# Own banks for the first k and v products, and redrawn places, in a decoder layer on one core

**Profile.** The page is one execution under the profiler, slowest core; times in us unless marked ns, Lnnn a source line. Parts: engine busy times, 40 slices in busy tenths (PEclk is TensorE's granted clock), DMA queues, the critical chain, the costliest instruction groups (busy, mean ns, idle before and its releaser), DMA issues. The chain is left out here.

```text
span 608.6 us, 17220 instructions
## 1 busy us (share of the span) xinstructions
PE 573.3 (94%) x6780; PEld 411.7 (68%) x6780; DVE 445.2 (73%) x1504; ACT 404.2 (66%) x520; POOL 314.0 (52%) x199
## 2 busy tenths in 40 slices
PE   7988889999999999999999999999999989899994
PEld 3534646777677767787687867786687756676664
DVE  2646678667887789788787888789878887276456
ACT  3326566876579665976589566975588657966661
POOL 6446425464357535754456445834566436255553
PEclk9998989999999999999999999999999999999998
DMA  5940120001100120003000220003000110000000
GB/s 114 265 128 20 30 80 11 21 13 29 46 22 2 46 72 11 13 3 91 29 20 3 57 64 20 3 18 102 2 22 3 34 57 4 3 19 1 2 18 18
DMA packets 31607, 23.08 MB, mean 38 GB/s; under 512 B 2808, under 2 KB 30216, under 8 KB 31528
## 3 DMA queue, kind: packets, MB, share of 16 engines
q1 hardware_dynamic: 30089, 20.78, 11.5%
q0 software_dynamic: 352, 0.43, 0.5%
q10 hardware_dynamic: 1087, 0.77, 0.5%
HBM read 13.90 MB, written 5.46 MB: 32 GB/s over the span
## 5 line engine op out<-in xcount | busy, mean ns | idle before, releaser
L554 POOL TENSOR_TENSOR gl<-g,gh 128x1024 f16<-128x1024 f32 x96 | 204.1, 2135 | 172.4 <-ACT gh L712 105.8
L723 ACT ACTIVATE g<-ps,b 128x512 f32<-128x512 f32 x256 | 168.6, 686 | 88.7 <-PE ps L1010 87.3
L1379 DVE SCALAR_TENSOR_TENSOR acc<-ps,cw,acc 128x128 f32<-128x128 f32 x448 | 126.0, 345 | 65.9 <-PE ps L1031 49.3
L1029 PE MATMUL ps<-w2h,gh 128*128 128x128 f16 x768 | 133.6, 219 | 1.9 <-DVE acc L1379 1.5
L1031 PE MATMUL ps<-w2h,gl 128*128 128x128 f16 x768 | 133.4, 219 | 0.0
L1030 PE MATMUL ps<-w2l,gh 128*128 128x128 f16 x768 | 133.4, 219 | 0.0
L1008 PE MATMUL ps<-x2h,w1h 128*128 128x512 f16 x256 | 98.1, 383 | 4.5 <-ACT g L723 4.5
L1009 PE MATMUL ps<-x2l,w1h 128*128 128x512 f16 x256 | 97.4, 380 | 0.0
L1010 PE MATMUL ps<-x2h,w1l 128*128 128x512 f16 x256 | 97.3, 380 | 0.0
L1029 PEld LDWEIGHTS ps<-w2h,gh 128*128 128x128 f16 x768 | 75.1, 98 | 18.1 <-issue 10.8
L1030 PEld LDWEIGHTS ps<-w2l,gh 128*128 128x128 f16 x768 | 75.1, 98 | 5.4 <-issue 1.6
(11 more groups left out here) (190 smaller groups left out, 893.6 us busy)
## 6 DMA issues: line engine op xcount, KB each, us to landing
q_rep<-q_parts SPq DMA_DIRECT2D x24, 128.0 KB
x<-in_x SPq DMA_DIRECT2D x8, 256.0 KB, 3.3
q_swap<-q SPq DMA_DIRECT2D x16, 128.0 KB, 2.1
w_stage<-in_L_ffn_w SPq DMA_DIRECT2D x1, 2048.0 KB, 9.9
q_parts<-qx SPq DMA_DIRECT2D x16, 128.0 KB, 2.1
k_rep<-k_parts SPq DMA_DIRECT2D x24, 77.0 KB
out<-fin SPq DMA_DIRECT2D x7, 256.0 KB, 2.4
g<-in_L_ffn_w SPq DMA_DIRECT2D x6, 256.0 KB, 5.5
```

The costliest lines, as they stand in the source:

```text
L554: pool.tensor_tensor(gl[:, j % SPLIT_RING, :, :], g32[:, e % RING, :, :], gh[:, j % SPLIT_RING, :, :], ALU.subtract).then_inc(s["lo"], 1)
L723: act.activation(g32[:, e % RING, h, :], bH[:, h, :], ACT.Gelu, bias=b1[:, e, h:h + 1], scale=1.0 / WS).then_inc(s["gelu"], 1)
L1029: pe.matmul(o, ghb, w2h[:, j, h, :], start=(h == 0), stop=False)
L1379: m = dve.scalar_tensor_tensor(out=(acc_all if e == E - 1 else acc)[:, b, :], in0=second_bank(f, e)[:, b * P:(b + 1) * P], scalar=cw[:, b, ...
```

**Timings so far.**

| what | value |
|---|---|
| median of 3 runs | 613.41 us (612.04 to 615.21) |
| the profiled execution's own time | 610.56 us |
| its span | 608.6 us |
| TensorE busy (PE) | 573.3 us, 94% |
| VectorE busy (DVE) | 445.2 us, 73% |
| ScalarE busy (ACT) | 404.2 us, 66% |
| GpSimd busy (POOL) | 314.0 us, 52% |
| mean granted clock of TensorE | 0.991 |

**Task.**

```python
# 1: linear attention, 16 heads of 8 channels
q = gelu(x @ Wq.T + bq) + 0.21
k = gelu(x @ Wk.T + bk) + 0.21
v = x @ Wv.T + bv
z = 1.0 / (einsum('bhnd,bhd->bhn', qh, kh.mean(axis=2)) + 1e-06)
kv = einsum('bhnd,bhne->bhde', rope(k) * scale, vh * scale)
out = einsum('bhnd,bhde->bhne', rope(q), kv) * z[..., None]
x = layernorm(x + (layernorm(out + x) * gamma + beta))
# 2: cross attention over the context, softmax of 16 heads
x = layernorm(x + (softmax(Q @ K.T / sqrt(8)) @ V) @ Wo + bo)
# 3: 16 experts of 128 -> 256 -> 128; a token takes the sum of its best 4, weighted
x = layernorm(x + sum(c[e] * (gelu(x @ w1[e] + b1[e]) @ w2[e] + b2[e])))
```

**Patch.** The k and v products of a group come in two halves (kv01 and kv23), which both used bE. In groups 0 and 1 they now get banks by a new function: group 0 uses bY and half of bH, group 1 uses bE and the same half of bH; a half in another bank than bE doesn't wait for the readers of bE. The first expert's products, which use bH, wait for those halves. All tables of places are redrawn, and the numbers of fillers (PE_FILL0 and PE_FILL1) too: 143 fillers become 110. The tables of ScalarE and GpSimd not shown here are redrawn in the same manner.

```diff
-PE_AT = dict(x_t=3, q=7, kv01=8, kv23=22, k_mean=28, kv=32, den=35, out=36, cx_t=43, v1=46, x1_t=54, k=54,
-             q_x=63, scores=(8, 8, 10, 12, 13, 14, 20, 20), max_t=26, scores_t=(29, 35, 39, 40), values=(39, 40,
-             42, 42), wo=55, x2_t=62, logits=0, c_t=57, b2=62, first=3, next=0, second=0, u_t=(43, 45), ao_t=49)
-ACT_AT = dict(x_t=3, q=5, kv23=25, cx_t=42, x1_t=54, k=55, q_x=63, max_t=27, scores_t=(32, 38, 39, 40), x2_t=62,
-              weights=0, c_t=61, gelu=1, high=3, u=(40, 45), ao_t=52)
-DVE_AT = dict(high=3, q=23, kv01=17, kv23=22, k_rot=26, k_mean=26, kv=31, den=33, out=33, norm1=37, norm2=41,
-              x1=49, v1=47, k=57, q_x=63, scores=(5, 8, 9, 11, 15, 16, 20, 20), max=22, pairs=(42, 47), wo=55,
-              x2=59, x2_t=61, logits=0, weights=3, cw=11, b2=61, combine=0, finish=51, q_sin=31, sums=31, xl=1,
-              cw_hl=42)
-POOL_AT = dict(x_beta=31, k_rot=22, q_rot=23, res=34, norm1=39, norm2=41, x1=21, x2=57, finish=27, low=2)
...
-PE_FIRST = dict(x_t=0, q=14, kv01=21, cx_t=26, kv23=40, v1=46, k=52, k_mean=51, kv=52, den=56, out=58, x1_t=58,
+PE_AT = dict(x_t=0, q=2, kv01=9, kv23=12, k_mean=21, kv=30, den=35, out=36, cx_t=43, v1=45, x1_t=54, k=52,
+             q_x=63, scores=(8, 8, 9, 10, 14, 14, 17, 19), max_t=21, scores_t=(28, 33, 38, 40), values=(38, 39,
+             41, 41), wo=53, x2_t=63, logits=0, c_t=55, b2=58, first=1, next=0, second=0, u_t=(42, 46), ao_t=50)
+ACT_AT = dict(x_t=1, q=8, kv23=15, cx_t=43, x1_t=57, k=55, q_x=63, max_t=25, scores_t=(30, 38, 39, 41), x2_t=63,
+              weights=5, c_t=56, gelu=2, high=3, u=(40, 45), ao_t=50)
+DVE_AT = dict(high=3, q=20, kv01=11, kv23=12, k_rot=24, k_mean=25, kv=29, den=35, out=36, norm1=37, norm2=41,
+              x1=50, v1=47, k=55, q_x=62, scores=(6, 6, 11, 12, 13, 14, 18, 18), max=19, pairs=(43, 47), wo=55,
+              x2=57, x2_t=63, logits=1, weights=1, cw=12, b2=59, combine=0, finish=51, q_sin=26, sums=38, xl=0,
+              cw_hl=35)
+POOL_AT = dict(x_beta=11, k_rot=15, q_rot=15, res=26, norm1=37, norm2=43, x1=38, x2=55, finish=53, low=2)
...
+PE_FIRST = dict(x_t=14, q=31, kv01=35, cx_t=16, kv23=38, v1=51, k=58, k_mean=38, kv=46, den=55, out=63, x1_t=63,
                 q_x=63)
-PE_EARLY = dict(scores=(0, 0, 4, 5, 5, 5, 5, 5), max_t=7, scores_t=(9, 14, 21, 30), values=(17, 30, 32, 36),
-                u_t=(39, 47), ao_t=51, wo=54, x2_t=63)
-PE_ONE = dict(x_t=0, q=0, kv01=0, kv23=1, k_mean=6, kv=12, den=18, out=23, cx_t=35, v1=51, k=53, x1_t=63,
-              q_x=63)
-PE_ZERO = dict(x_t=0, q=1, kv01=6, kv23=9, k_mean=26, kv=29, den=30, out=31, cx_t=39, v1=44, x1_t=51, k=56,
-               q_x=63, scores=(4, 5, 6, 8, 13, 13, 19, 20), max_t=23, scores_t=(27, 29, 34, 36), values=(33, 35,
-               38, 39), wo=50, x2_t=63, logits=0, c_t=48, b2=52, first=2, next=0, second=2, u_t=(40, 45),
-               ao_t=47)
...
-DVE_FIRST = dict(q=4, kv01=0, kv23=5, v1=31, k_rot=8, k_mean=33, q_sin=11, k=53, kv=41, den=43, out=44,
-                 norm1=57, norm2=57, x1=60, q_x=61, xl=0)
-DVE_EARLY = dict(scores=(0, 0, 0, 0, 0, 0, 0, 9), max=12, pairs=(26, 27), wo=55, x2=61, x2_t=63)
-DVE_ONE = dict(q=0, kv01=0, kv23=6, k_rot=14, k_mean=14, q_sin=16, kv=16, den=20, out=24, norm1=24, v1=34,
-               norm2=26, k=38, x1=35, q_x=62, xl=0)
...
-POOL_FIRST = dict(x_beta=49, k_rot=0, q_rot=2, res=41, norm1=54, norm2=55)
...
+PE_EARLY = dict(scores=(0, 0, 0, 0, 0, 0, 0, 0), max_t=1, scores_t=(5, 8, 19, 26), values=(11, 23, 28, 34),
+                u_t=(38, 39), ao_t=48, wo=61, x2_t=63)
+PE_ONE = dict(x_t=0, q=0, kv01=1, kv23=2, k_mean=6, kv=8, den=18, out=19, cx_t=32, v1=36, k=45, x1_t=62, q_x=63)
+PE_ZERO = dict(x_t=0, q=10, kv01=12, kv23=15, k_mean=21, kv=29, den=30, out=31, cx_t=46, v1=48, x1_t=59, k=56,
+               q_x=63, scores=(4, 5, 8, 9, 11, 12, 13, 15), max_t=20, scores_t=(24, 29, 33, 38), values=(32, 34,
+               45, 47), wo=55, x2_t=63, logits=3, c_t=50, b2=58, first=0, next=0, second=1, u_t=(47, 49),
+               ao_t=53)
...
+DVE_FIRST = dict(q=7, kv01=11, kv23=8, v1=31, k_rot=12, k_mean=15, q_sin=17, k=42, kv=22, den=36, out=39,
+                 norm1=39, norm2=43, x1=47, q_x=63, xl=0)
+DVE_EARLY = dict(scores=(2, 2, 4, 4, 5, 5, 6, 6), max=9, pairs=(44, 47), wo=53, x2=53, x2_t=60)
+DVE_ONE = dict(q=11, kv01=15, kv23=14, k_rot=15, k_mean=15, q_sin=16, kv=17, den=17, out=21, norm1=27, v1=33,
+               norm2=32, k=52, x1=53, q_x=56, xl=0)
...
+POOL_FIRST = dict(x_beta=11, k_rot=7, q_rot=13, res=13, norm1=29, norm2=49)
...
-PE_FILL0 = dict(q=2, kv01=12, kv23=5, k_mean=1, kv=1, den=2, out=0, v1=6, k=0, x1_t=42, q_x=3)
-PE_FILL1 = dict(q=19, kv01=4, kv23=4, scores=0, max_t=0, scores_t=20, kv=2, den=0, out=0, k_mean=7, values=25,
-                wo=2, q_x=1, x2_t=6, v1=3, x1_t=1, u_t=31)
...
-HIGH_W = (44, 56, 67, 68, 68, 76, 122)
-LOW_W = (76, 78, 80, 80, 92, 96, 124)
-SCALE_W = (119,)
-ROWS_W = (17, 59)
+PE_FILL0 = dict(q=2, kv01=0, kv23=0, k_mean=7, kv=0, den=0, out=0, v1=0, k=0, x1_t=44, q_x=4)
+PE_FILL1 = dict(q=21, kv01=0, kv23=0, scores=0, max_t=0, scores_t=12, kv=5, den=0, out=0, k_mean=0, values=16,
+                wo=4, q_x=4, x2_t=6, v1=0, x1_t=1, u_t=30)
...
+HIGH_W = (30, 56, 60, 67, 73, 79, 125)
+LOW_W = (77, 78, 83, 89, 90, 104, 127)
+SCALE_W = (17,)
+ROWS_W = (13, 48)
...
@@ -307,6 +306,12 @@
         def values_bank(g):
 
             return bY if first_group(g) else bE
+
+        def keys_bank(a, j):
+
+            if isinstance(a, int) and a < 2:
+                return ((bY, bE)[a], bH[:, 1, :])[j]
+            return bE
 
         def min_groups(n):
 
@@ -798,12 +803,13 @@
                 for j in range(2):
                     if p == at[("kv01", "kv23")[j]]:
                         fill(("kv01", "kv23")[j])
-                        if j == 0:
-                            since(pe, "qg", a + 1)
-                        else:
-                            since(pe, "v", 2 * a + 1)
+                        if keys_bank(a, j) is bE:
+                            if j == 0:
+                                since(pe, "qg", a + 1)
+                            else:
+                                since(pe, "v", 2 * a + 1)
                         for b in range(2):
-                            o, tok = bE[:, b * 2 * P:(b + 1) * 2 * P], slice((2 * j + b) * P, (2 * j + b + 1) * P)
+                            o, tok = keys_bank(a, j)[:, b * 2 * P:(b + 1) * 2 * P], slice((2 * j + b) * P, (2 * j + b + 1) * P)
                             pe.matmul(o, xh[:, tok], wkvh[:, :, :], start=True, stop=False)
                             pe.matmul(o, xh[:, tok], wkvl[:, :, :], start=False, stop=False)
                             m = pe.matmul(o, xl[:, tok], wkvh[:, :, :], start=False, stop=True)
@@ -1001,6 +1007,8 @@
                 n = E * f + e
                 if e == 0:
                     since(pe, "x2l", f + 1)
+                    if first_group(f):
+                        since(pe, "v", 4)
                 for h in range(HALF):
 
                     since(pe, "gelu", HALF * (n - 1) + h + 1)
@@ -1150,7 +1158,7 @@
                         if j == 0:
                             dve.wait_ge(s["ld_wide"], 16 * 2)
                             since(dve, "kv_p", a)
-                        both = bE.rearrange("p (b i n) -> p b i n", b=2, i=2)
+                        both = keys_bank(a, j).rearrange("p (b i n) -> p b i n", b=2, i=2)
                         for i, (to, name) in enumerate(((kb, "kb"), (v, "v"))):
                             dve.scalar_tensor_tensor(out=to[:, 2 * j:2 * j + 2, :], in0=both[:, :, i, :], scalar=1.0 / WS,
                                                      in1=wide_b(wide[:, i, :], 2), op0=ALU.mult, op1=ALU.add).then_inc(s[name], 1)
```

More of the change, by code:

```diff
@@ L121 @@
-POOL_FIRST = dict(x_beta=49, k_rot=0, q_rot=2, res=41, norm1=54, norm2=55)
-POOL_EARLY = dict(x1=8, x2=53)
-POOL_ONE = dict(x_beta=37, k_rot=29, q_rot=36, res=36, norm1=40, norm2=51)
-POOL_ZERO = dict(x_beta=20, k_rot=21, q_rot=23, res=23, norm1=23, norm2=34, x1=0, x2=57, finish=16, low=2)
-FILL_START = 17
-PE_FILL0 = dict(q=2, kv01=12, kv23=5, k_mean=1, kv=1, den=2, out=0, v1=6, k=0, x1_t=42, q_x=3)
-PE_FILL1 = dict(q=19, kv01=4, kv23=4, scores=0, max_t=0, scores_t=20, kv=2, den=0, out=0, k_mean=7, values=25,
-                wo=2, q_x=1, x2_t=6, v1=3, x1_t=1, u_t=31)
@@ new lines @@
+ACT_FIRST = dict(x_t=0, q=3, cx_t=15, kv23=3, k=27, x1_t=36, q_x=44)
+ACT_EARLY = dict(max_t=18, scores_t=(30, 34, 34, 43), u=(42, 44), ao_t=56, x2_t=63)
+ACT_ONE = dict(x_t=0, q=15, kv23=20, cx_t=44, k=51, x1_t=61, q_x=61)
+ACT_ZERO = dict(x_t=0, q=10, kv23=18, cx_t=44, x1_t=61, k=59, q_x=63, max_t=19, scores_t=(26, 27, 32, 43),
+                x2_t=63, weights=11, c_t=49, gelu=0, high=3, u=(40, 46), ao_t=54)
+DVE_FIRST = dict(q=7, kv01=11, kv23=8, v1=31, k_rot=12, k_mean=15, q_sin=17, k=42, kv=22, den=36, out=39,
+                 norm1=39, norm2=43, x1=47, q_x=63, xl=0)
@@ new lines @@
```

(15 more changed lines are left out.)

**After the run.** Change in run time: -1.4%.

The changed kernel takes 604.36 us (602.29 to 604.49, four runs) against 613.6 us before: a ratio of 0.9857, 95% interval 0.9825 to 0.9889, so 1.4% or about 9.2 us less. The two profiled executions differ by less, 610.56 and 604.33 us (spans 608.6 and 602.2), since the one of before lies 3 us under its median.

What follows compares the result with a forecast made beforehand. TensorE was taken to bound the repeating groups, counted as even, so the gain had to come from the lead-in: four steps, together 6.4 us, some lost where x_beta and kx stand on the path, giving 607 us, between 600 and 614.

Steps and rivals of the forecast that it cites:

- the repeating groups have little idle time to win, so I take them as even: Repeating groups: TensorE is busy 64.26 us in a stretch of 65 us, so no gain or loss was counted there.
- four steps of the lead-in, 6.4 us: Lead-in, first 87 us: four steps on the path to the first FFN product, together 6.4 us, some of it lost.
- k and v of group 0, about 2 us: Lead-in, group 0: k and v products follow q at once without twelve fillers ahead; last half near 15 us, not 17.5.
- conversions behind the maxima and the transposes of the maxima, 3.2 us: Lead-in: group 1's conversions go behind VectorE's score maxima, 1.5 us; transposes no longer wait behind fillers and a product, 1.7 us.
- the q product behind the first FFN product, 1.2 us: Lead-in's end: group 2's q product, 86.18 to 87.41 us at low clock, now comes after the first FFN product: about 1.2 us.
- The strongest way to the other side: Repeating groups: GpSimd's later power makes new waits, 1.5 us in each of seven, 10.5 us lost; slower by over 0.5%: 0.13.
- the first three steps: Lead-in: group 0's k and v, about 2 us; group 1's conversions, about 1.5 us; transposes of the maxima, 1.7 us.

**Why the prediction's direction held and its main step failed.**

The prediction was 607 us, 6.4 us saved; the kernel took 604.36, 9.2 us less than 613.6. The time lay in the range, but the gain came from another place than the prediction named: that the number fits is luck.

**The main cause is the redrawn order in the bodies with experts.** Put alone into the kernel before, these tables took it from 613.43 to 604.98 us, 1.3% of the 1.4%. A body is counted here from one x2l to the next, a subtraction on VectorE that comes once in it. In the traces five bodies in the middle took 66.3 to 67.2 us each before and 65.7 to 65.9 with these tables, and the seven between the first x2l and the last together 463.7 and 455.2 us.

**Step "the repeating groups have little idle time to win, so I take them as even": failed.** It read TensorE's busy time, 64.26 us in a stretch of 65. But a body of before, 66.75 us long, has 831 products that show as 65.87 us busy, and after the change the same 831 products show as 64.92 us busy in 65.65; the idle time fell only from 0.88 to 0.73 us. Most of what was gained stood as busy. A product shown as 0.38 us long is followed by the next one 0.22 us after its start, so a wait of up to 0.16 us hides in "busy". The Trainium skill, in "Perfetto Trace Analysis", section "Identifying the Most-Contended Engine", calls the busy share of matmuls no good measure of how close a kernel is to its roofline, as pipelined instructions look smaller in the trace, and names, beside the share of peak arithmetic, the busy share of the weight loads instead. The trace agrees: in these two bodies the products' share hardly moves, 98.7 and 98.9%, while that of the weight loads rose from 74.1 to 75.3%, the same 49.4 us in a shorter body.

A part of the 1 us is the wait for the gelu of expert 0: its products stood right ahead of those of expert 1, 0.56 us from start to start; now the next group's q product stands between, and the distance is 0.22 us. With that one place put back the distance was 0.51 us and the body 66.2 us long instead of 65.7. Only 0.29 of these 0.5 us is this wait; the rest is one for the input of the q product, which neither kernel had. The time of that kernel, 604.27 us, shows no loss. Another part is the copied queries, for which the first scores waited in three of the five bodies of before, up to 0.6 us: these bodies took 66.8 to 67.2 us, the two without that wait 66.3 and 66.4. Putting the query product earlier by itself removed that wait and made the kernel 0.4% slower through a new one. The rest of the 1 us isn't isolated.

**Step "four steps of the lead-in, 6.4 us": the steps came about, most of their gain didn't show in the whole change.** In the traces the first FFN product starts 1.4 us earlier (86.03 against 87.41).

- *k and v of group 0, about 2 us*: the last v ended at 15.2 us instead of 17.5. It was given back. TensorE now stood idle 1.09 and 2.20 us before the products for the mean of k (k_mean) and of k with v (kv), and the granted clock, 1.00 there before, was at half (1.2 of 2.4 GHz) from 17.3 to 27.6 us; kv took 2.08 us instead of 1.16, and the transposes of x1, the linear attention's result, began at 37.15 us instead of 35.36. Fifteen more fillers (products of zeros that nobody reads) in those two waits kept the clock full, brought the transposes to 33.58 us and the first FFN product 2.1 us forward; that kernel took 600.52 us, and the other 1.8 us of its gain are a half clock in the next to last body that its trace doesn't have. The Trainium skill ("TensorE: Matmul & The Clock Gate", section "What's actually happening") says that "the default state is throttled, and activity releases the throttle"; this run agrees: with the fillers the granted clock was 1.00 from 10 to 30 us, without them 0.87 and 0.62. The prediction saw fillers only as something in the way.
- *conversions behind the maxima and the transposes of the maxima, 3.2 us*: the maxima were ready 0.8 us earlier (1.5 forecast) and the transposes followed at once, at 53.53 us instead of 56.00. Of these 2.5 us only 0.6 were left at the third product of the transposed scores (64.95 against 65.55 us), at full clock: the last product of group 1's linear attention, which waits for its denominators, now stands ahead of it. Then the clock was at half from 68.5 to 75.4 us, where the products of the values and of the context's v (v1) took 1.94 and 1.99 us (1.08 and 1.04 before), and v1 now stands ahead of the transposes of u, the products of the values; the reciprocals of the softmax's sums began at 75.27 us instead of 74.53. No run tells these apart.
- *the q product behind the first FFN product, 1.2 us*: the order came about, through the tables of the first body with experts; the first FFN product followed x2l directly and in this trace at full clock. But ScalarE's load of an activation table (1.28 us), which ran ahead of the products before, now stands between the products of expert 0 and their gelu, and TensorE waits 1.09 us there: that gelu starts at 88.22 us instead of 89.00, with the q product still to come.

**What the own banks bring:** nothing alone. With the old places the kernel took 612.49 us against 612.47.

**The strongest way to the other side**, that new waits such as VectorE's for GpSimd's power would cost the repeating bodies 10.5 us, didn't come: in the stretch from 150 to 480 us VectorE's waits have none for GpSimd, and TensorE waits for VectorE's combination only once, 0.2 us.

**What stays open** is the lead-in's share. The redrawn lead-in with the own banks alone took the kernel from 613.43 to 608.32 us, while the repeating tables alone already give nearly the whole change (604.98 against 604.36): 5.1 and 8.5 us, together 4.4 more than the 9.2 of the whole. The 5.1 us are close to the 5.2 that the first three steps add up to, but the traces don't show them in the lead-in: the first x2l starts at 84.7, 86.0, 86.5 and 88.4 us in four traces with the old places there and at 84.3, 85.3 and 86.7 in three with the new ones, 1 us less in the mean. Of the 4.4 us, 1.8 are the half clock that the whole change's trace has in the next to last body and that of the repeating tables alone hasn't. The granted clocks of the single executions point the same way for the rest: 0.983 to 0.988 with the repeating tables alone, 0.974 to 0.980 with the whole change, by the medians about 14 us more at half clock. The fifteen fillers took away 13 us of half clock in the trace and 3.8 us of time; at that price 14 us would cost about 4 us. That is an estimate from one pair of kernels, not shown by a run.

**What to carry to other kernels.**

Where an engine reads as 99% busy, measure the period of a repeating body and the distance from start to start of its instructions: a wait shorter than the pipelined tail of an instruction doesn't show as idle. Count in whole bodies, not in stretches of a round length. Put independent work between a product and the product that needs its result's buffer, and try such orders together, since one place moved alone can turn one wait into another. When a wait ahead of TensorE is removed or moved, look at the granted clock behind it before counting the gain.

**What was not expected of the hardware.**

The half clock falls into different places in different executions: in the trace of the changed kernel it begins at 17.3, 48.0, 68.5 and 515.7 us, and in that of the kernel with one place of the later bodies put back, whose lead-in is the same, at 20.4, 51.1, 71.6 and 518.8. The first FFN product then started at 86.0 and 87.5 us. The spread between executions of one program (602.2 to 607.7 us for that kernel) goes with it: of 27 executions of the kernel before, the ten with a mean granted clock of 0.987 or more took 609.9 to 613.4 us, and the five with 0.980 or less 613.5 to 617.3. What decides in which executions the clock falls isn't known: from 510 to 515 us TensorE was busy 3.39 of 5 us both in the changed kernel and in that with fifteen more fillers, and only in the first did the clock fall behind it.
